# Attention in a conditioned transformer block: where P is normalised

**Profile.** The page is one execution under the profiler, slowest core; times in us unless marked ns, Lnnn a source line. Parts: engine busy times, 40 slices in busy tenths (PEclk is TensorE's granted clock), DMA queues, the critical chain, the costliest instruction groups (busy, mean ns, idle before and its releaser), DMA issues.

```text
span 283.7 us, 7097 instructions
## 1 busy us (share of the span) xinstructions
PE 263.9 (93%) x3006; PEld 222.9 (79%) x3006; DVE 189.0 (67%) x287; ACT 157.6 (56%) x313; POOL 96.9 (34%) x94
## 2 busy tenths in 40 slices
PE   7879996776899979999999999999999999999995
PEld 7859775555677768898878788989777889988885
DVE  5880347745869877756478987754699865556653
ACT  4248355426585866563666968365465773145540
POOL 1475104541094346240235552512324642040000
PEclk9979978879999999999999999999999999999999
DMA  6434202200020000010120000000000000100002
GB/s 253 141 100 148 76 5 79 76 2 0 2 72 4 2 0 3 2 38 21 26 70 2 0 2 2 18 18 21 22 0 3 2 0 2 55 18 2 0 0 76
DMA packets 6656, 9.70 MB, mean 34 GB/s; under 512 B 993, under 2 KB 5345, under 8 KB 6625
## 3 DMA queue, kind: packets, MB, share of 16 engines
q1 hardware_dynamic: 6336, 8.70, 9.5%
q10 hardware_dynamic: 288, 0.56, 0.5%
HBM read 7.15 MB, written 2.10 MB: 33 GB/s over the span
## 4 chain that ended last, share of the span: by engine, by line
PE 79%; DVE 9%; ACT 3%; issue 2%; POOL 2%; DVEq 0%; ACTq 0%; POOLq 0%
PE ps_m L287 26%; PE ps_m L563 12%; PE ps_a L287 10%; PE ps_c L511 5%; PE ps_c L287 3%; PE ps_a L477 3%; PE ps_a L459 2%; PE ps_c L491 2%; PE ps_a L563 2%; PE ps_c L563 2%; DVE sum_inv L1220 2%; PE ps_c L500 1%; DVE sum_inv L1254 1%; PE ps_c L519 1%; PE ps_a L386 1%
## 5 line engine op out<-in xcount | busy, mean ns | idle before, releaser
L287 PE MATMUL ps_m<-h_hi,w_hi 128*128 128x512 f32 x116 | 49.6, 428 | 1.5 <-ACT gate L838 1.5
L287 PE MATMUL ps_m<-h_lo,w_hi 128*128 128x512 f32 x116 | 45.6, 393 | 0.0
L287 PE MATMUL ps_m<-h_hi,w_lo 128*128 128x512 f32 x116 | 45.5, 392 | 0.0
L844 ACT ACTIVATE g_hi<-gate 128x512 fp32r<-128x512 f32 x32 | 20.3, 635 | 37.6 <-DVE gate L1296 37.6
L975 POOL TENSOR_TENSOR s_sb<-s_sb,s_max 128x1024 f32<-128x1024 f32 x12 | 23.4, 1954 | 29.9 <-DVE s_max L1247 29.9
L1288 DVE SCALAR_TENSOR_TENSOR gate<-ps_m,vec,gate 128x512 f32<-128x512 f32 x28 | 20.9, 747 | 13.5 <-PE ps_m L287 10.6
L995 POOL TENSOR_TENSOR g_lo<-gate,g_hi 128x512 fp32r<-128x512 f32 x12 | 15.9, 1328 | 35.1 <-ACT g_hi L844 35.1
L563 PE MATMUL ps_m<-w_hi,g_hi 128*128 128x256 f32 x96 | 27.8, 289 | 0.0
L287 PEld LDWEIGHTS ps_m<-h_hi,w_hi 128*128 128x128 f32 x116 | 21.8, 188 | 7.4 <-ACT gate L838 2.2
L563 PE MATMUL ps_m<-w_lo,g_hi 128*128 128x256 f32 x96 | 27.0, 281 | 0.0
L563 PE MATMUL ps_m<-w_hi,g_lo 128*128 128x256 f32 x96 | 27.0, 281 | 0.0
(11 more groups left out here) (158 smaller groups left out, 635.6 us busy)
## 6 DMA issues: line engine op xcount, KB each, us to landing
w_raw<-weights SPq DMA_DIRECT2D x7, 512.0 KB, 3.6
x_in<-x SPq DMA_DIRECT2D x4, 512.0 KB, 3.8
out<-y SPq DMA_DIRECT2D x16, 128.0 KB, 1.8
s_sb<-mod_w ACTq DMA_DIRECT2D x1, 512.0 KB, 5.1
w_raw<-weights SPq DMA_DIRECT2D x1, 256.0 KB, 6.0
w_pr<-proj_w SPq DMA_DIRECT2D x1, 256.0 KB, 4.1
proj_b<-rows SPq DMA_DIRECT2D x1, 128.0 KB, 5.9
mlp_b<-rows SPq DMA_DIRECT2D x1, 128.0 KB, 4.5
```

Of the source, the lines that this page charges most:

```text
L287: last = pe.matmul(dst, lhs[a][:, k, lhs_at], rhs[b][:, k, rhs_at], start=(k == 0 and (a, b) == PARTS[0]), stop=(k == n - 1 and (a, b) == ...
L844: act.activation(g_hi[:, j, :], gate[:, j % 2, :], ACT.Copy).then_inc(g_hi_done, 1)
```

**Timings so far.**

- median of 3 runs: 283.49 us
- the profiled execution's own time, its span: 285.47 us, 283.7 us
- mean granted TensorE clock: 0.976 of full speed
- TensorE busy: 263.9 us, 93%
- VectorE busy: 189.0 us, 67%
- ScalarE busy: 157.6 us, 56%
- POOL busy: 96.9 us, 34%
- chain that ended last: TensorE, VectorE, ScalarE: 79%, 9%, 3%
- reciprocal of the sums (L1254), 128x256: 12 times 1,757 ns
- multiplication of the output (L1258), 128x256: 12 times 425 ns

**Computes.**

```python
h = _adaln(x, c, ...)                                # by token norm, scale and shift by sequence
qkv = (h @ qkv_w.T).reshape(B, N, 3, HEADS, HEAD_DIM)
attn = jnp.einsum('bhnd,bhmd->bhnm', q, k) * HEAD_DIM ** (-0.5)
attn = jnp.where(mask == 0, -jnp.inf, attn)
attn = jnp.where(all_inf, 0.0, attn)
p = jax.nn.softmax(attn, axis=-1)
out = jnp.einsum('bhnm,bhmd->bhnd', p, v).transpose(0, 2, 1, 3).reshape(B, N, C)
x = x + out @ proj_w.T + proj_b
h = _adaln(x, c, ...)
x1, x2 = jnp.split(h @ w1.T + b1, 2, axis=-1)
x = x + jax.nn.silu(x1) * x2 @ w2.T + b2
```

**Patch.** P is normalised in `s_sb`, ahead of the transposition. After the exponential VectorE sums each head's 64 elements of each row (`p_sums`) and inverts the 16 sums of a row; POOL multiplies P by them (`p_scale`); the transposition waits for that. The ones product and `normalise_o` are gone from groups 1 to 3, and ScalarE copies the output to `o_t` (`o_copy`). The order on the engines is changed with it: the exponential stands ahead of the second gate parts on ScalarE, the subtraction of the maximum ahead of `y_bias` on POOL, and `scores_max` right behind `scores_masked` on VectorE. Group 0 is as it was. The diff is cut: declarations, constants and semaphores are left out.

```diff
@@ -465,7 +466,7 @@
             def p_transposed(g, t):
 
                 a = TILES * (g - 1) + t
-                pe.wait_ge(exp_done, a + 1)
+                pe.wait_ge(p_scaled, a + 1)
                 pe.wait_ge(s_masked, a - t + min(t + 2, TILES))
                 if a > 0:
                     pe.wait_ge(pt_first, a)
...
@@ -481,18 +482,13 @@
 
                 n = TILES * g + t
                 a = n - TILES
+                pe.wait_ge(pt_first, a + 1)
+                pe.wait_ge(pt_second, a + 1)
                 if t > 0:
-                    pe.wait_ge(sum_inverted, n)
+                    pe.wait_ge(o_done, n)
+                    pe.wait_ge(x1_done, n)
                 else:
                     pe.wait_ge(vdiag_built, 2 * TILES * g)
-                for r in range(ROWS):
-                    pe.wait_ge((pt_first, pt_second)[r // 2], a + 1)
-                    for c in range(CK):
-                        last = pe.matmul(ps_sum[row_tile(r), c, :], head_ones[:].rearrange("p h d -> p (h d)"),
-                                         p_t[:, r // 2, 2 * (r % 2) + c, :], start=True, stop=True)
-                last.then_inc(sum_done, 1)
-                if t > 0:
-                    pe.wait_ge(x1_done, n)
                 for c in range(CK):
                     for b in range(BT):
                         at = slice(b * SEQ, (b + 1) * SEQ)
...
@@ -812,6 +808,13 @@
                     act.activation(p_t[:, half].rearrange("p j (h q) -> p (j h) q", q=SEQ),
                                    ps_spt[:, 8 * half:8 * half + 8, 1, :], ACT.Copy).then_inc(copied, 1)
 
+            def o_copy(g, t):
+
+                n = TILES * g + t
+                act.wait_ge(pv_done, n + 1)
+                act.wait_ge(proj_done, n)
+                act.activation(o_t[:], ps_o, ACT.Copy).then_inc(o_done, 1)
+
             def x1_squares(g, t):
                 n = TILES * g + t
                 act.wait_ge(x1_done, n + 1)
...
@@ -849,6 +852,8 @@
                     a, b = 2 * t + lead, 2 * t + 1 + lead
                     gate_parts(m, a)
                     p_copies(g, t)
+                    if t + 1 < TILES:
+                        exps(g, t + 1)
                     if t == 3:
                         x1_norm(g, 1)
                     if t > 0:
...
@@ -858,10 +863,11 @@
                     if t + 1 < TILES:
                         g_first(m, a)
                         gate_parts(m, b)
-                        exps(g, t + 1)
+                        o_copy(g, t)
                     else:
                         if b < FJ:
                             gate_parts(m, b)
+                        o_copy(g, t)
                         g_first(m, a)
                     if t == 1 or t == 3:
                         x1_norm(g, t - 1)
...
@@ -919,8 +925,8 @@
                 if more:
                     q_copy(g + 1)
                     v_placed(g + 1, 0)
+                    exps(g + 1, 0)
                     v_placed(g + 1, 1)
-                    exps(g + 1, 0)
 
             x_squares(0)
             w_split_hi(0)
...
@@ -975,6 +981,12 @@
                 pool.tensor_tensor(s_v, s_v, s_max[:, t % 2, :].unsqueeze(2).broadcast_to([P, HEADS, SEQ]),
                                    ALU.subtract).then_inc(max_subtracted, 1)
 
+            def p_scale(g, t):
+                pool.wait_ge(p_inverted, TILES * (g - 1) + t + 1)
+                s_v = s_sb[:, t % 2, :].rearrange("p (h k) -> p h k", h=HEADS)
+                pool.tensor_tensor(s_v, s_v, p_inv[:, t % 2, :].unsqueeze(2).broadcast_to([P, HEADS, SEQ]),
+                                   ALU.mult).then_inc(p_scaled, 1)
+
             def x1_power(g, t):
                 n = TILES * g + t
                 pool.wait_ge(x1_squared, n + 1)
...
@@ -1004,13 +1016,15 @@
 
             def stage_x(g, m, more):
                 for t in range(TILES):
+                    if t + 1 < TILES:
+                        subtract_max(g, t + 1)
                     y_bias(m, t)
                     if t > 0:
                         x1_power(g, t - 1)
-                    if t + 1 < TILES:
-                        subtract_max(g, t + 1)
                     if more and t == 1:
                         x_power(g + 1)
+                    if t + 1 < TILES:
+                        p_scale(g, t + 1)
                     g_second(m, 2 * t + 1)
 
             def v_cleared(t):
...
@@ -1035,6 +1049,7 @@
                 v_cleared(3)
                 x1_power(0, 3)
                 subtract_max(1, 0)
+                p_scale(1, 0)
                 x_bias(1)
 
             def stage_y(g, more):
...
@@ -1042,6 +1057,7 @@
                 if more:
                     x_bias(g + 1)
                     subtract_max(g + 1, 0)
+                    p_scale(g + 1, 0)
 
             pool.wait_ge(consts_ready, 1)
             x_power(0)
...
@@ -1246,16 +1260,17 @@
                 dve.wait_ge(s_masked, a + 1)
                 dve.tensor_reduce(s_max[:, t % 2, :], heads(s_sb[:, t % 2, :]), AX_X, ALU.max).then_inc(max_done, 1)
 
-            def normalise_o(g, t):
-
-                n = TILES * g + t
-                inv = sum_inv[:].rearrange("p (c q) -> p c q", c=CK)
-                dve.wait_ge(sum_done, n - TILES + 1)
-                dve.reciprocal(inv, ps_sum).then_inc(sum_inverted, 1)
-                dve.wait_ge(pv_done, n + 1)
-                dve.wait_ge(sum_inverted, n + 1)
-                dve.wait_ge(proj_done, n)
-                dve.tensor_tensor(o_t[:], ps_o, inv, ALU.mult).then_inc(o_done, 1)
+            def p_sums(g, t):
+
+                a = TILES * (g - 1) + t
+                dve.wait_ge(exp_done, a + 1)
+                if a > 0:
+                    dve.wait_ge(p_inverted, a)
+                dve.tensor_reduce(p_sum[:], heads(s_sb[:, t % 2, :]), AX_X, ALU.add).then_inc(p_summed, 1)
+                dve.wait_ge(p_summed, a + 1)
+                if a > 1:
+                    dve.wait_ge(p_scaled, a - 1)
+                dve.reciprocal(p_inv[:, t % 2, :], p_sum[:]).then_inc(p_inverted, 1)
 
             def x1_add(g, t):
                 n = TILES * g + t
...
@@ -1316,19 +1331,19 @@
                         x1_add(g, t - 1)
                     if lead:
                         g_second(m, 2 * t)
-                    if 0 < t < TILES - 1:
-                        scores_max(g, t + 1)
                     if more and t == 2:
                         x_clamp(g + 1)
                     gate_up(m, a)
                     gated(m, a)
-                    normalise_o(g, t)
+                    if t + 1 < TILES:
+                        p_sums(g, t + 1)
                     if t > 0:
                         x1_clamp(g, t - 1)
                     if b < FJ:
                         gate_up(m, b)
                     if t + 2 < TILES:
                         scores_masked(g, t + 2)
+                        scores_max(g, t + 2)
                     if b < FJ:
                         gated(m, b)
                     if not lead:
...
@@ -1366,6 +1381,7 @@
                 gate_up(0, 0)
                 gated(0, 0)
                 scores_max(1, 1)
+                p_sums(1, 0)
 
             def stage_y(g, m, more):
                 x1_add(g, TILES - 1)
...
@@ -1388,6 +1404,7 @@
                 if more:
                     scores_masked(g + 1, 1)
                     scores_max(g + 1, 1)
+                    p_sums(g + 1, 0)
 
             heads_and_rows()
             cond_silu_()
```

More of the change, by code:

```diff
@@ L119, in block_kernel @@
         v_diag = sb("v_diag", [P, TILES, PAIRS, BT, 2, D])
-        head_ones = sb("head_ones", [P, 2, D])
+        p_sum = sb("p_sum", [P, HEADS])
+        p_inv = sb("p_inv", [P, 2, HEADS])
         ones_m = sb("ones_m", [P, 4, D])
@@ L151, in block_kernel @@
         ps_o = ps_c[:, 0, 0:CK * P].rearrange("p (c q) -> p c q", c=CK)
-        ps_sum = ps_c[:, 1, 0:CK * P].rearrange("p (c q) -> p c q", c=CK)
         ps_proj = ps_c[:, 0, 2 * P:2 * P + C]
@@ L184, in block_kernel @@
         pt_done, pt_first, pt_second = sem("pt_done"), sem("pt_first"), sem("pt_second")
-        vdiag_zeroed, vdiag_built, sum_done = sem("vdiag_zeroed"), sem("vdiag_built"), sem("sum_done")
+        vdiag_zeroed, vdiag_built = sem("vdiag_zeroed"), sem("vdiag_built")
+        p_summed, p_inverted, p_scaled = sem("p_summed"), sem("p_inverted"), sem("p_scaled")
         v_done, v_copied = sem("v_done"), sem("v_copied")
@@ L1071, in _ @@
             dve.memset(ones_m[:], 0.0).then_inc(zeroed, 1)
-            dve.memset(head_ones[:], 0.0).then_inc(zeroed, 1)
             dve.wait_ge(ident_ready, 2)
@@ L1090, in heads_and_rows @@
                                   .broadcast_to([P, CK, BT, SEQ]), -1.0, None, ALU.mult).then_inc(consts_built, 1)
-                dve.wait_ge(zeroed, 4)
+                dve.wait_ge(zeroed, 3)
                 for hp in range(2):
-                    dve.memset(head_ones[hp * SEQ:(hp + 1) * SEQ, hp, :], 1.0)
                     last = dve.memset(ones_m[:, 3 * hp, :], 1.0)
```

**Forecast.** The prediction took TensorE to bound the second to fourth groups of tiles and summed 283.5 - 5 (ones product) + 14 (stage starts) + 9 (inside stages) = 301.5, predicting 301 us, range 291 to 308.

**Effect.** Change in run time: +10.7%.

The changed kernel takes 314.62 us, the median of 4 runs (311.98 to 316.21), against 283.62 us for the kernel before (4 runs): 31.0 us more, a ratio of 1.107 with a 95% interval of 1.101 to 1.113. Slower was forecast, but to 301 us and at most 308.

What follows compares the result with a forecast made beforehand.

Steps and rivals of the forecast that it cites:

- TensorE bounds these stages, so every new wait is paid: Second to fourth groups of tiles: TensorE is busy nearly all the time, so savings on it count and new waits cost.
- The removed ones product gives 5 us: TensorE's chain, 0.59 us per tile over 12 tiles: about 7 us at most, counted as 5 us saved.
- The start of each stage comes 4.7 us later, 14 us in all: First transposition of P in three stages: some 4.7 us later with TensorE idle, 14 us added.
- The four lengths of the prediction: Chain at a stage's start: maximum 1.22 us, first tile's sums 1.2, small reciprocal about 0.2, POOL's scaling of P 1.9.
- The new order costs 1.5 us for each of six tiles, 9 us: Inside a stage: the maximum ahead of the second gate product and the late output copy add 1.5 us per tile, 9 us.
- the sum took each wait at its own length: Waits of TensorE at the stages' starts: 14 us counted for three, with no term for a lower clock behind them.
- inside a stage the new chain was put at nothing: Tiles inside a stage: 9 us counted for moved maximum and late output copy, no term for waiting on sums and scaling.
- The way in which the prediction had the time end on the other side: Waits overlap with unseen slack: 1 us per stage start, nothing inside, 7 us back, 279.5 us; chance of within 2% 0.06.

**Why the prediction was right in its direction and wrong in its size.**

The main cause of the 31.0 us is that the normalising of P became a serial chain ahead of the transposition, which TensorE waits for. With the sums, the reciprocal and the scaling taken out of the changed kernel, and all else left, it took 288.14 us instead of 314.62: that chain is 26.5 us. In the trace of the changed kernel TensorE stands for 19.8 us in front of the transposition for POOL's scaling, five times; keeping TensorE busy with products that nobody reads in those waits, so that the granted clock stayed at 1.00 behind them, gave 6.9 us back (307.76 us), which is the price of the lower clock. The two do not add up to the 26.5 us exactly, as other waits became shorter: those for the banks that take the next gate or up product are 4.5 us in the changed kernel and 8.1 in the one without the chain.

Point by point, as the prediction counted from 283.5 us:

- **TensorE bounds these stages, so every new wait is paid.** Right in the main: it went from 93% to 85% busy, and its share of the chain from 79% to 50%. Not every wait is paid in full: with the sums ahead, two waits of 2.8 and 2.9 us inside the stages were taken away and only 1.5 us came back.
- **The removed ones product gives 5 us.** Right in size: the kernel before with only the new order took 292.85 us, and the one with that order and neither the old normalising nor the new 288.14, so the removed work gave 4.7 us, less what ScalarE's copy of the output costs.
- **The start of each stage comes 4.7 us later, 14 us in all.** Right, in its mechanism and its size. The four lengths of the prediction add up to 4.5 us, which it rounded up to 4.7. The maximum took 1.22 us, the sums 1.21, the reciprocal 0.25 and the scaling 1.90 (2.22 in the first stage); TensorE stood for 5.05, 4.55 and 4.57 us, 14.2 together, and the three starts come 4.8, 4.7 and 4.0 us later. Why they are that long was also right: with the first tile's sums moved ahead of the second tile's masking and maximum the last two waits fell to 1.68 us and the time to 302.05.
- **The new order costs 1.5 us for each of six tiles, 9 us.** Right for the order by itself: the kernel before with only the three moves took 292.85 us, 8.5 us more. The maximum between masking and gate product holds ScalarE's reading of the bank for the next product, and TensorE waited 7.6 us for such banks, against 1.5 before. In the changed kernel these waits are only 4.5 us, and the late copy of the output adds 1.8, so the 9 us are probably more than the order costs there; no run parts it.
- **Failed: the sum took each wait at its own length.** What the clock takes behind a wait was put at nothing. After each wait of 4.6 to 5.1 us the trace has TensorE at 0.50 of its clock for about 5 us: the transposition took 1.97 us instead of 1.06, the products behind it 0.63 instead of 0.39, and the step to the second transposition 11.3 us instead of 9.4, with a shorter list of work. The kernel with TensorE kept busy in its waits measured this term: 6.9 us.
- **Failed: inside a stage the new chain was put at nothing, without a reason.** The prediction priced only the order there, and it did not follow POOL's order to the third transposition of the first two stages. POOL stands 3.44 us in the inverse root for the next group's norm, which waits for ScalarE's squares, while the inverse sums lie ready: the scaling begins 3.9 us after them; TensorE waited 2.77 and 2.89 us, 5.7 together.

With these two terms the sum is 301.5 + 6.9 + 5.7 = 314.1 us, against 314.62 measured. That agreement is partly luck, since the terms do not add exactly: the 9 us for the order are probably too many, and with the scaling put ahead of the inverse root, on top of the sums moved ahead, the two waits were gone, and the time went only from 302.05 to 300.51 us, a step within the intervals. The place of the miss is sure: between the first and the fourth transposition of the three stages 17.9 us were added, where the prediction's terms leave 9 - 5 = 4, while the starts were as forecast. The step to the third transposition fell by 3.1 us and the next one grew by 0.8 and 1.6, since TensorE then waited for the banks of the next products instead. What of the 5.7 us is a cost of POOL's order alone thus stays open between about 1.5 and 4 us.

The way in which the prediction had the time end on the other side, a start of 1 us per stage and 7 us given back, did not happen: the starts cost what their chain adds up to, since VectorE, POOL and the transposition stood one behind the other with nothing between them.

**What to carry to other kernels.**

When a pass moves ahead of the engine that bounds a kernel, add up the whole chain to that engine in the order in which each engine works it, what stands ahead of it included: here a 1.2 us sum behind another tile's masking and maximum, and a 1.9 us pass behind a wait for a third engine, cost far more than their 3 us. A wait of 4 to 5 us on TensorE should be priced with the clock behind it, here 2 us more for each at a stage's start. When one of several waits is taken away, look at the next step before counting it as gained.

**What the runs showed that was not expected.**

- After 4.55 us without work TensorE had half of its clock for 5 us; after 1.68 us it had all of it. Over the 5 us behind a wait the clock was 0.50 after 3.60 us in one execution and 0.66 after 3.58 us in another kernel's; it was 0.66 after 2.89 us in the changed kernel and 1.00 after 2.88 us with the sums ahead. So waits of about the same length do not cost the same each time. The changed kernel's four runs spread from 311.98 to 316.21 us with mean clocks of 0.950 to 0.940.
- Products of the identity with 128x128 float32 took 7.76 us for 34 of them, 0.23 us each, while eight transpositions of the same size took 1.04 us, 0.13 each. Whoever fills a wait with such products must price them by their own row.
- VectorE's subtraction for `g_lo` took 2.39 us at 178.50, while POOL's scaling ran from 178.05 to 180.34; at 167.54, with POOL idle, it took 0.68. Its mean went from 711 ns to 887, 3.5 us over 20 of these. Not all of that is the scaling's: the kernel with only the new order, and the one without sums and scaling, both have 772 ns, so 1.2 us came with the order. VectorE's multiplication that forms the gate (`gated`) went from 717 ns to 816, 3.2 us over 32, and that was the order: with the order alone it is 845. The Trainium skill, "SBUF — State Buffer", section "Who interferes with whom", says that a VectorE instruction with two inputs in SBUF contends with a POOL instruction that reads SBUF; the trace agrees with the 2.39 us against 0.68. What this gave to the total was not measured by itself; with the first tile's sums and the third tile's scaling moved ahead, where all passes are kept, the steps of the second stage are 8.92, 10.76 and 10.71 us, and without any sums and scaling 8.89, 11.12 and 10.67, so no cost of it is seen there.
